# An adaptive layer-norm block on 8 cores: two small loads move behind ScalarE's rounding of the first piece of Wk

## The chip, the cores and the metric

One Trainium2 chip, all 8 cores (two dies of four: cores 0 to 3 and 4 to 7). Each core takes one sample of the batch and runs the same program; the cores exchange nothing. The metric is the device time of the slowest core in microseconds (us).

## The reference, cut to what is computed

```python
mod = (silu(c) @ wmod).reshape(8, 6, 1, 512)        # sa, ca, ga, sb, cb, gb of each sample
ga, gb = sign(ga) * max(|ga|, 0.25), sign(gb) * max(|gb|, 0.25)
h = layernorm(x) * (1 + ca) + sa                    # x: 8 samples x 2048 rows x 512
x = x + ga * attention(h)      # 16 heads' scale, windows of 128 keys every 64 rows, averaged; Wq Wk Wv Wo
h = layernorm(x) * (1 + cb) + sb
x = x + gb * (h @ W.T + b + h @ (up_aux @ (lora_up @ (lora_down @ down_aux))).T)
```

The scores are taken over all 512 columns, so q and k need not be made separately: `(h Wq + bq)(h Wk + bk)^T` is `h (Wq Wk^T) h^T` and terms of the biases. Everything is float32; a product is made of three float32r matmuls, high x high, high x low and low x high, of values split into a rounded part and the rest.

## The kernel before, in words

A core has 16 tiles of 128 rows. The program is written out by hand for each engine (SyncE, TensorE, ScalarE, VectorE, GpSimd), with semaphores between them; each engine's order is the order of its code. Ahead of the loop over tiles stands a set-up, and in its first 20 us lies the change.

**Loads.** SyncE issues Wk's first piece, Wq's first piece (L244, 256 KB each, with a semaphore each), then the pieces 1 to 3 of Wq and Wk together (L246, 512 KB each), then the rows of the modulation CA (`stage<-wmodT`, 1 MB), four tiles of x, and later Wv and Wo, the modulations SA, GA, GB, CB and SB, each when its buffer is free. ScalarE issues two small loads from its own queue: `c_col` (L611, 128 x 4 floats, 2 KB) and `bias_c` (L612, 128 x 12 floats, 6 KB).

**ScalarE.** After those two issues it waits for a constant of GpSimd's and runs one Exp on a spare column (L615, which brings in the table). `split_qk(j)` waits for the piece j of Wk and rounds it, then that of Wq (L560, tile `uT<-x_sb`). Then:

```python
split_qk(0)
act.wait_ge(in_c, 16)
act.activation(e_col[:], c_col[:], ACT.Exp, scale=-1.0).then_inc(e_made, 1)   # L618
act.wait_ge(silu_step, 3)
repeat(silu_rep, silu_c[:]).then_inc(silu_rep_made, 1)                       # L564
split_qk(1)
```

and the pieces 2 and 3, the copy of silu's row out of PSUM, and the repeated bias columns (L564, `v_sb<-bias_c`), which are the first reader of `bias_c`. VectorE subtracts the rounded part from each piece as it comes (L753, `uT`), and between the pieces 0 and 1 makes silu(c) of `e_col` in three small operations (L853 to L857).

**TensorE.** It runs 20 matmuls on the identity to warm up (L343), then for each piece j the 12 matmuls of `M = Wq Wk^T` into four banks (L305 to L307); each piece needs both low parts (`wk_lo`, `wq_lo`). Behind piece 0 it waits for `silu_rep_made` and transposes silu(c) into a row (L361). M, the bias rows, Wv with Wo, and the first tiles' transposes follow.

**VectorE's modulations** (L810) multiply each landed `wmodT` load by silu's row and sum it: CA, SA, GA, GB, CB, SB; the load of GA waits for CA's products, that of GB for SA's, that of CB for GB's, since `stage` holds two of them.

**The loop** over the 16 tiles then runs attention and feed-forward on all engines.

Of the kernel before, what the change touches and what calls it, by code (L numbers as in the profile page):

```python
# [30 lines left out]
def adaln_block_program(nc, x, wq_wk, wv_wo, wmodT, wT, bias_cols, bo, b, down_cols, down_aux, up_cols,  # L31
# [20 lines left out]
    with ExitStack() as ctx:  # L52
        def sb(name, shape, dt=F32):
            return ctx.enter_context(nc.sbuf_tensor(name, shape, dt))

        def sem(name):
            return ctx.enter_context(nc.semaphore(name))
# [35 lines left out]
        bias_c = sb("bias_c", [P, 3, CH])  # L93
# [4 lines left out]
        c_col, e_col, silu_c = [sb(n, [P, CH]) for n in ("c_col", "e_col", "silu_c")]  # L98
# [53 lines left out]
        in_c, in_bias, in_lora, in_up, in_down, in_bo, in_b, in_wt, x_out = [  # L152
            sem(n) for n in ("in_c", "in_bias", "in_lora", "in_up", "in_down", "in_bo", "in_b", "in_wt", "x_out")]
# [80 lines left out]
        with nc.Block() as block:  # L234
# [323 lines left out]
            def _(act):  # L558
                def high(dst, src, made):
                    act.activation(dst, src, ACT.Copy).then_inc(made, 1)  # L560
# [44 lines left out]
                def split_qk(j):  # L605

                    for w in (1, 0):
                        act.wait_ge(in_qk[j] if j else in_first[w], 16)
                        high(uT[:, HI, w, j, :], qk_raw[:, j, w, :], qk_hi)

                act.dma_start(c_col[:], c_cols).then_inc(in_c, 16)  # L611
                act.dma_start(bias_c[:], bias_cols).then_inc(in_bias, 16)  # L612

                act.wait_ge(pool_init, 1)
                act.activation(act_spare[:], minus_half[:, 0:1], ACT.Exp)  # L615
# [587 lines left out]
```

## Time and profile before

| | |
|---|---|
| three runs | 265.41 us median (264.61, 265.41, 277.41) |
| the profiled execution's own time | 264.42 us |
| its span on the slowest core (core 4) | 262.6 us |
| spans of the eight cores | 259.5, 262.3, 260.4, 262.1, 262.6, 260.2, 262.4, 260.0 us |
| busy on core 4 | PE 247.3 us (94%), DVE 202.2 (77%), ACT 146.9 (56%), POOL 79.7 (30%) |

The time is a launch's, the span runs from the first to the last instruction of the slowest core; 1.8 us lie around it. Times in rows are counted from the start of a core's own span. PE is TensorE's matmuls, DVE VectorE, ACT ScalarE, POOL GpSimd; SPq and ACTq are the issuing of loads from SyncE's and ScalarE's queues.

### The profile page before, as it was taken

Reading aid. Unit: us, or ns where it says so; the run is one execution under the profiler, and the core shown is the slowest. Engines: PE = TensorE matmul, PEld = TensorE weight load, DVE = VectorE, ACT = ScalarE, POOL = GpSimd, SP = SyncE. Lnnn points to the kernel's source line nnn. Section 1 sums busy time; section 2 is a strip of 40 time slices with the busy share of each in tenths; the row PEclk is TensorE's granted clock in tenths of the full one; section 3 lists DMA queues with packets and bytes.
Section 4 is the critical chain, followed back from the end, with each engine's and each line's share of the span. In section 5 each row is a group of like instructions: output and inputs, shape, how many; then the busy total and the mean of one; then the engine's idle time right before and its main releaser. Section 6 shows DMA issues by size and latency. Waiting matters only on the chain.

```text
span 262.6 us, 3838 instructions; the slowest of 8 cores (259.5 to 262.6 us)
## 1 busy us (share of the span) xinstructions
PE 247.3 (94%) x1244; PEld 199.5 (76%) x1244; DVE 202.2 (77%) x538; ACT 146.9 (56%) x393; POOL 79.7 (30%) x86
## 2 busy tenths in 40 slices
PE   7899999859979699999999999999999999999984
PEld 7787555548658488888888888888888887888864
DVE  1489478697989897979797979867586867886764
ACT  3545766897656564747465574746354346446422
POOL 2011001351494672405050504304040422432220
PEclk9999999999999979999999999999999999999999
DMA  6999985624160011010101010110101010110012
GB/s 119 314 317 330 317 244 177 200 82 160 46 194 2 1 40 40 4 40 1 42 1 40 0 42 0 40 41 4 40 0 42 0 40 0 40 44 35 5 42 80
DMA packets 10679, 21.06 MB, mean 80 GB/s; under 512 B 1294, under 2 KB 1550, under 8 KB 10660
## 3 DMA queue, kind: packets, MB, share of 16 engines
q1 hardware_dynamic: 10372, 20.82, 24.8%
q8 instruction: 10, 0.16, 0.3%
q14 instruction: 9, 0.07, 0.1%
q10 hardware_dynamic: 288, 0.01, 0.1%
HBM read 16.63 MB, written 4.19 MB: 79 GB/s over the span
## 4 chain that ended last, share of the span: by engine, by line
PE 71%; DVE 15%; ACT 5%; DMA 5%; issue 2%; POOL 0%; DVEq 0%; SPq 0%; ACTq 0%
PE bank_o L305 5%; PE bank_o L307 5%; PE bank_o L306 5%; PE bank_v L305 5%; PE bank_v L306 5%; PE bank_v L307 5%; DVE stage L810 5%; PE bank_s L305 3%; PE bank_s L307 3%; PE bank_s L306 3%; PE bank_t L509 3%; PE bank_y L305 3%; PE bank_y L307 3%; DMA x_sb<-wq_wk 3%; PE bank_y L306 3%; DMA stage<-wmodT 3%
## 5 line engine op out<-in xcount | busy, mean ns | idle before, releaser
L569 ACT ACTIVATE bank_t<-bank_t,modc 128x128 f32<-128x128 f32 x116 | 42.8, 433 | 2.3 <-PE bank_t L317 1.5
L735 ACT ACTIVATE soft<-bank_s,neg_max 64x128 f32<-64x128 f32 x64 | 22.7, 357 | 30.0 <-DVE neg_max L1019 29.8
L1152 POOL TENSOR_TENSOR x_sb<-x_sb,r_row 128x512 f32<-128x512 f32 x16 | 20.7, 1294 | 47.1 <-DVE kap L983 47.0
L305 PE MATMUL bank_v<-vo_w,hT 128*128 128x512 f32 x68 | 26.7, 393 | 0.0
L306 PE MATMUL bank_v<-vo_w,hT 128*128 128x512 f32 x68 | 26.6, 392 | 0.0
L307 PE MATMUL bank_v<-vo_w,hT 128*128 128x512 f32 x68 | 26.5, 390 | 0.0
L305 PE MATMUL bank_o<-ff_w,h2T 128*128 128x512 f32 x60 | 23.8, 396 | 0.9 <-DVE h2T L753 0.9
L560 ACT ACTIVATE pT<-bank_s 128x256 fp32r<-128x256 f32 x16 | 6.1, 381 | 32.5 <-PE bank_s L484 32.5
L307 PE MATMUL bank_o<-ff_w,h2T 128*128 128x512 f32 x60 | 23.4, 390 | 0.0
L306 PE MATMUL bank_o<-ff_w,h2T 128*128 128x512 f32 x60 | 23.4, 389 | 0.0
L1157 POOL TENSOR_TENSOR x_sb<-x_sb,r_row 128x512 f32<-128x512 f32 x16 | 20.6, 1290 | 4.4 <-DVE n L1050 4.4
L305 PE MATMUL bank_s<-hT,uT 128*128 128x256 f32 x64 | 19.1, 299 | 0.0
L810 DVE CUSTOM_DVE_ANT_0 stage<-stage,r_row 128x512 f32<-128x512 f32 x24 | 17.4, 772 | 1.4 <-DMA stage<-wmodT 1.4
L306 PE MATMUL bank_s<-hT,uT 128*128 128x256 f32 x64 | 18.2, 285 | 0.0
L307 PE MATMUL bank_s<-hT,uT 128*128 128x256 f32 x64 | 18.2, 285 | 0.0
L1079 POOL TENSOR_TENSOR rstd<-ve,minus_half 128x1 f32<-128x1 f32 x8 | 4.6, 574 | 42.7 <-DVE ve L761 42.7
L305 PE MATMUL bank_y<-v_sb,pT 128*128 128x512 f32 (+1 forms) x32 | 13.8, 430 | 2.2 <-DVE pT L753 2.2
L1161 POOL TENSOR_TENSOR rstd<-ve,minus_half 128x1 f32<-128x1 f32 x16 | 8.8, 551 | 22.8 <-DVE ve L761 22.8
L307 PEld LDWEIGHTS bank_v<-vo_w,hT 128*128 128x128 f32 x68 | 12.8, 188 | 2.8
L305 PEld LDWEIGHTS bank_v<-vo_w,hT 128*128 128x128 f32 x68 | 12.8, 188 | 2.5 <-DVE v_sb L753 0.3
L306 PEld LDWEIGHTS bank_v<-vo_w,hT 128*128 128x128 f32 x68 | 12.8, 188 | 2.1
L983 DVE CUSTOM_DVE_ANT_0 junk<-x_sb,z_row,kap 128x512 f32<-128x512 f32 x16 | 13.9, 868 | 0.6
(238 smaller groups left out, 683.5 us busy)
## 6 DMA issues: line engine op xcount, KB each, us to landing
stage<-wmodT SPq DMA_DIRECT2D x6, 1024.0 KB, 12.8
x_sb<-x SPq DMA_DIRECT2D x16, 256.0 KB, 8.4
out<-x_sb SPq DMA_DIRECT2D x15, 256.0 KB, 2.0
x_sb<-wv_wo SPq DMA_DIRECT2D x4, 512.0 KB, 13.5
x_sb<-wq_wk SPq DMA_DIRECT2D x3, 512.0 KB, 9.7
stage<-wT SPq DMA_DIRECT2D x1, 1024.0 KB, 7.6
x_sb<-wq_wk SPq DMA_DIRECT2D x2, 256.0 KB, 5.1
r_row<-bo SPq DMA_DIRECT2D x1, 256.0 KB, 3.9
```

The costliest lines, as they stand in the source:

```text
L305: pe.matmul(o, left(HI), right(HI), start=start, stop=False)
L306: pe.matmul(o, left(HI), right(LO), start=False, stop=False)
L307: return pe.matmul(o, left(LO), right(HI), start=False, stop=stop)
L509: last = pe.transpose(o[:, chunk(k)], n2[:, chunk(k)], ident[:])
L560: act.activation(dst, src, ACT.Copy).then_inc(made, 1)
L569: last = act.activation(bank[:, chunk(k)], bank[:, chunk(k)], ACT.Identity, bias=modc[:, bias, k:k + 1], scale=modc[:, scale, k:k + 1])
L735: last = act.activation(dst[rows, keys], scores[rows, keys], ACT.Exp, bias=neg_max[rows, half + w:half + w + 1], scale=SCALE, accum_out=su ...
L810: dve.tensor_tensor_reduce(src[:, k, :], src[:, k, :], silu_row[:], 1.0, 0.0, ALU.mult, ALU.add, modc[:, kind, k:k + 1]).then_inc(mod_made, 1)
L983: dve.tensor_tensor_reduce(junk[:], x_sb[:, t, :], z_row[:], rstd1[:, t:t + 1], kap_0[:], ALU.mult, ALU.add, kap[:, t:t + 1]).then_inc(kap ...
L1152: pool.tensor_tensor(xt, xt, r1_row[:], ALU.add).then_inc(r1_added, 1)
L1157: pool.tensor_tensor(xt, xt, r2_row[:], ALU.add).then_inc(r2_added, 1)
L1161: pool.tensor_tensor(rstd2[:], ve2[:], minus_half[:, 0:1], ALU.pow).then_inc(rstd2_made, 1)
```

## The change

ScalarE's two issues leave the head of its program. They are made inside `split_qk`, for piece 0, between the rounding of Wk's piece and the wait for Wq's. Nothing else is changed: the same loads, the same waits on `in_c` and `in_bias`, the same sizes.

```diff
@@ -607,9 +607,9 @@
                     for w in (1, 0):
                         act.wait_ge(in_qk[j] if j else in_first[w], 16)
                         high(uT[:, HI, w, j, :], qk_raw[:, j, w, :], qk_hi)
-
-                act.dma_start(c_col[:], c_cols).then_inc(in_c, 16)
-                act.dma_start(bias_c[:], bias_cols).then_inc(in_bias, 16)
+                        if j == 0 and w == 1:
+                            act.dma_start(c_col[:], c_cols).then_inc(in_c, 16)
+                            act.dma_start(bias_c[:], bias_cols).then_inc(in_bias, 16)
 
                 act.wait_ge(pool_init, 1)
                 act.activation(act_spare[:], minus_half[:, 0:1], ACT.Exp)
```

## Rows read from the trace of the kernel before

**Rows 1.** The page, core 4: parts 3 and 4, the small queue and the chain.

```profile
q10 hardware_dynamic: 288, 0.01, 0.1%
...
PE 71%; DVE 15%; ACT 5%; DMA 5%; issue 2%; POOL 0%; DVEq 0%; SPq 0%; ACTq 0%
```

**Rows 2.** Spans of three cores and their mean granted clock.

```profile
core 3: 262.1 us, clock 0.987
core 4: 262.6 us, clock 0.993
core 5: 260.2 us, clock 0.992
```

**Rows 3.** Chain that ended last, core 4: start us, us, what.

```profile
1.17 6.96 DMA x_sb<-wq_wk
...
45.61 6.60 DMA stage<-wmodT
```

**Rows 4.** The same view of core 3.

```profile
3.32 13.08 DMA stage<-wmodT
```

**Rows 5.** ScalarE in order of time, core 4: start us, us, engine, line, operation.

```profile
0.74 0.42 ACTq L611 DMA_DIRECT2D c_col<-c_cols  x1
1.19 0.45 ACTq L612 DMA_DIRECT2D bias_c<-bias_cols  x1
...
4.04 0.63 ACT L560 ACTIVATE uT<-x_sb 128x512 fp32r<-128x512 f32 x1 [0.88 <-DMA x_sb<-wq_wk]
8.15 0.63 ACT L560 ACTIVATE uT<-x_sb 128x512 fp32r<-128x512 f32 x1 [3.49 <-DMA x_sb<-wq_wk]
8.69 0.19 ACT L618 ACTIVATE e_col<-c_col 128x4 f32<-128x4 f32 x1
10.03 0.63 ACT L564 ACTIVATE junk<-silu_c 128x512 f32<-128x512 f32 x1 [1.15 <-DVE silu_c L857]
10.57 2.39 ACT L560 ACTIVATE uT<-x_sb 128x512 fp32r<-128x512 f32 x4
...
14.78 0.71 ACT L564 ACTIVATE v_sb<-bias_c 128x256 fp32r<-128x256 f32 x2
```

**Rows 6.** VectorE in order of time, core 4, window 11 to 12.6 us.

```profile
11.21 1.95 DVE L753 TENSOR_TENSOR uT<-x_sb,uT 128x512 fp32r<-128x512 f32 x3 [1.22 <-ACT uT L560]
```

**Rows 7.** TensorE in order of time, core 4, pieces 0 and 1.

```profile
9.56 0.50 PE L305 MATMUL bank_s<-uT 128*128 128x512 f32 x1 [0.99 <-DVE uT L753]
...
12.43 0.60 PE L361 MATMUL bank_t<-ident,junk 128*128 128x128 f32 x4
12.79 0.48 PE L305 MATMUL bank_s<-uT 128*128 128x512 f32 x1
```

**Rows 8.** ScalarE in order of time, core 5.

```profile
3.41 1.32 ACT L560 ACTIVATE uT<-x_sb 128x512 fp32r<-128x512 f32 x2 [0.25 <-DMA x_sb<-wq_wk]
4.63 0.19 ACT L618 ACTIVATE e_col<-c_col 128x4 f32<-128x4 f32 x1
```

**Rows 9.** TensorE in order of time, core 5.

```profile
1.53 7.28 PE L343 MATMUL bank_v<-ident 128*128 128x128 f32 x40 [1.53 <-POOL ident L1095]
...
11.76 0.48 PE L305 MATMUL bank_s<-uT 128*128 128x512 f32 x1
```

**Rows 10.** DMA issues of core 4: KB, median us from issue to landing.

```profile
c_col<-c_cols ACTq DMA_DIRECT2D x1, 2.0 KB, 3.4
bias_c<-bias_cols ACTq DMA_DIRECT2D x1, 6.0 KB, 7.1
```

**Rows 11.** The same view of core 5.

```profile
c_col<-c_cols ACTq DMA_DIRECT2D x1, 2.0 KB, 2.8
```

**Rows 12.** Stretches of core 4: last three columns are granted clock, DMA share, GB/s.

```profile
4.00:6.00 2.00, 2.00 (x12) 2.00 (x11) 0.69 (x1) 0.63 (x1) 0.00 (x0) 1.00 0.42 95
6.00:8.00 2.00, 2.00 (x18) 2.00 (x18) 0.00 (x0) 0.00 (x0) 0.00 (x0) 1.00 0.97 251
...
90.00:100.00 10.00, 9.13 (x43) 7.64 (x42) 8.98 (x21) 7.79 (x24) 6.91 (x7) 0.83 0.10 26
```

## Prediction

> **What bounds the kernel now.** The time is that of the slowest core, so I read the spans of the cores first. They fall into two groups: core 4 ends at 262.6 us and core 3 at 262.1, core 5 already at 260.2 [rows 2]; cores 1 and 6 stand with core 4, cores 0, 2 and 7 with core 5. Only what moves the late group moves the time. The page's chain says that TensorE sets 71% of the span and loads 5% [rows 1], but the change touches the first 15 us only, so the head of the chain decides. On core 4 it begins with the load of Wq's first piece, 6.96 us from 1.17 on [rows 3], and goes through ScalarE's rounding at 8.15 [rows 5], VectorE's subtraction, and TensorE's first matmul at 9.56, before which TensorE stood idle for 0.99 us [rows 7]. From there it runs over TensorE, ScalarE and VectorE without a load until the modulation CB, at 45.61 [rows 3]: a delay of TensorE's work on M on this core has nothing to absorb it ahead of the loop. On core 3 the chain begins elsewhere, with the load of the modulation CA, 13.08 us from 3.32 on [rows 4]: such a core has some room in the work on M.
>
> The loads themselves show what parts the two groups. On core 4 ScalarE finds Wk's piece at 4.04 and Wq's not before 8.15, having waited 3.49 us [rows 5]. On core 5 both are rounded in one go from 3.41 on [rows 8]. Between 4 and 6 us the loads of core 4 move 95 GB/s, from 6 to 8 us 251 again [rows 12]: there is a dip, and on the late cores it catches the end of Wq's piece.
>
> **The change, part by part.**
>
> *Taken from the head of ScalarE.* Two issues, 0.42 + 0.45 = 0.87 us [rows 5]. The table load and the spare Exp move up by as much, but ScalarE then waits for Wk anyway (0.88 us on core 4 [rows 5], 0.25 on core 5 [rows 8]). Worth nothing.
>
> *Put behind the rounding of Wk.* The same 0.87 us of issuing, now between 4.04 and 4.67 at the earliest and 5.5 at the latest on core 4. What is queued behind it on ScalarE is Wq's rounding, which starts at 8.15: covered by 2.6 us. On core 5 there is no such cover, Wq's rounding slips from about 4.1 to 4.9 or 5.0; but there TensorE is in its warm-up until 1.53 + 7.28 = 8.81 [rows 9], and rounding and subtraction take 1.3 us (two steps, as 8.15 to 9.56 less the gaps on core 4), so this is hidden too. If the warm-up were gone, it would cost 0.87 us. SyncE's queue isn't touched and GpSimd's issues nothing here.
>
> *The bias load.* It is issued at 4.5 to 5.1. Its slowest landing in the rows is 7.1 us [rows 10], so it lands by 12.2; its first reader starts at 14.78 [rows 5]. Nothing.
>
> *The load of c.* This one counts. Before, it was issued at 0.74 and landed 3.4 us later, at 4.1 [rows 5, 10], long before the Exp of `e_col` at 8.69. Now it is issued at 4.04 (if the queue issues while the rounding runs) to 4.67 (if it waits for its end). The trace shows no small load issued in the dip. Its landing lies between the quickest, 2.8 us [rows 11], and the slowest, 7.1 us, the bias load, which fell into the dip on this very core [rows 10]: from 4.04 + 2.8 = 6.8 to 4.67 + 7.1 = 11.8. The bias load landed at 1.19 + 7.1 = 8.3, together with Wq's piece. The load of c comes 3 us behind it, into the same dip, and each of its packets takes turns with those of the big pieces once they flow again at 251 GB/s [rows 12]. I take the row of the bias load as nearest and put c shortly behind it, at 9.2. The Exp then starts at 9.2 in place of 8.69: 0.5 us late.
>
> *Who waits for that.* ScalarE is held at `in_c`, behind it stand the repeat of silu(c) (10.03) and the rounding of piece 1 (10.57) [rows 5], and VectorE's subtraction of piece 1 and then TensorE. The two subtractions that TensorE needs start at 11.21; three starts fall before 12.6, so they follow at some 0.61 us, and the second ends at 11.21 + 0.61 + 0.69 = 12.5 [rows 6]. TensorE takes piece 1 at 12.79 [rows 7]: 0.3 us of slack. TensorE's own wait for the repeat has more, 12.43 against 10.03 + 0.63 = 10.66 [rows 5, 7]. So 0.5 us less 0.3 is left, 0.2, and as the chain runs on without a load it reaches the end. From both sides: with c at 6.8 the cost is nothing, with c at 11.8 it is 3.1 - 0.3 = 2.8 us.
>
> *The queue made free.* The small queue's 288 packets took 0.1% of the span of 16 engines, some 0.26 us on each [rows 1]. Taken out of the way of Wk and Wq this brings these in 0 to 0.26 us sooner; but piece 1 waits for c in the forecast, so it gives nothing back. If c were in time it would, up to 0.26.
>
> *The early cores.* Core 5 now has its Exp at 4.63 [rows 8] and takes piece 1 at 11.76 [rows 9]. With c at 9.2 its repeat starts at 10.5 (8.69 to 10.03 on core 4), the rounding of piece 1 at 11.1, and the subtraction ends at 13.0 (10.57 to 12.5 on core 4), so TensorE takes piece 1 1.3 us late. That makes 261.5 of 260.2 at most, still under core 4. The cover that the early cores lose costs nothing while the late ones are late.
>
> *Beside the trace.* The trace shows that c and the bias load took 3.4 and 7.1 us on core 4, one ahead of and one in the dip [rows 10, 12]. The Trainium skill ("DMA: Bandwidth & Descriptors", section "Latency and other measured facts") says that an access to HBM takes 0.2 us on average and 2 us at high load, and that the fixed cost of a load grows with it. By that rule this change is wrong-headed, as it moves a load that was issued on idle memory to the busiest moment; as an estimate from that page, c's landing takes 1.8 us more than its 3.4, which is 4.7 + 5.2 = 9.9 and 0.9 us of delay in place of 0.2. The rows allow either.
>
> **The sum.** 0.2, with a tenth for the coarser grain of waits: +0.3 us. The profiled execution took 264.42 us, so 264.7 on its own scale. The undisturbed times shown are 264.42, 264.61 and 265.41, mean 264.8; on that scale I forecast **265.1 us**.
>
> **The rivals.**
>
> *Wq escapes the dip (faster).* The late cores miss it by little: their Wk comes at 4.04, that of core 5 at 3.41 [rows 5, 8]. If the 0.26 us freed on the engines lets Wq's last packets through ahead of it, core 4 becomes like core 5: 262.6 - 260.2 = 2.4 us at most, less what the late c costs the early cores (1.3), so 1 to 2.4 us: 262.4 to 263.8, say 263.0. For it: nothing else in the trace separates the groups. Against it: the gap in Wk's arrival is 0.6 us and the freed time at most 0.26, and all of four late cores must escape.
>
> *All hidden (same).* c lands by 8.7 to 9.0 and the change costs nothing: 264.8, or 264.5 with the freed queue. For it: the slack of 0.3 us and a landing of 3.4 us ahead of the dip. A change that did nothing of what it says, because the queue of ScalarE issued the loads at the same time as before, would give the same number; against that stands that an issue follows the code's order behind a wait for Wk.
>
> *c is caught in full (slower).* The price is the bias load's 7.1 us, which c now pays itself: it lands at up to 11.8, ScalarE stands 3.1 us at `in_c`, TensorE runs dry before piece 1, and 2.8 us reach the end, 267.4 to 267.6. It decides from the point where c lands later than 8.69 + 0.3 = 9.0; at 11.8 all other cores are late as well. If TensorE's granted clock fell behind such a gap as it did to 0.83 from 90 to 100 us [rows 12], 10 x 0.17 = 1.7 us more; but the 0.99 us of idle at 8.6 were followed by 1.00.
>
> **How the numbers follow.** The forecast (c some tenths late, 264.8 to 265.8) 0.47; all hidden 0.22, the issue not moved in effect 0.02; Wq escapes 0.14; c caught in full 0.15. The range reaches down to the 262.9 of the escape and up to 267.4 of the full catch. A change under 2%, 5.3 us, is about what a measurement of this kernel can't tell from none: below 259.5 no case reaches but by accident, 0.01; above 270.1 only a full catch with the lost clock and more, 0.03; the rest, 0.96, is within 2%.
>
> **What would show it.** On core 4 or whichever is last: the issue of c at 4.0 to 4.7, its landing time in the issues' view, the start of the Exp (9.2 by the forecast, 8.7 if hidden, 11.8 if caught), ScalarE's wait before the Exp put down to the load of c, and TensorE's first matmul of piece 1 (13.0 by the forecast against 12.79). Whether Wq's rounding still stands at 7.4 to 8.2 on the late cores or at 4 to 5 tells the escape. The prediction is wrong if the dip moves or is caused by the small loads themselves, or if a later load makes up for the delay.

## The result and the profile after

The changed kernel takes 270.16 us (median of four, 268.99 to 270.59) against 265.01 us before (264.61 to 265.41 in three of its four executions): ratio **1.0205**, 95% interval 1.0167 to 1.0244. By that ratio it is slower by 5.4 us, outside the predicted range. That it is slower is clear; whether it is slower by more than 2% isn't, as the interval reaches from below to above. In a part of the runs below one die's cores had a lower granted clock from start to end, whatever the kernel; where that leaves a kernel without an undisturbed time, it is compared by the mean span of its undisturbed cores (mean clock above 0.97) against those of the kernel before on the same chip.

The profiled execution took 270.24 us, its span on the slowest core, now core 0, is 268.4 us. No group of early cores is left; the earliest is core 3:

```profile
core 0: 268.4 us, clock 0.979
...
core 2: 266.9 us, clock 0.980
core 3: 265.0 us, clock 0.986
```

To be seen here, beside the spans: the mean granted clock fell to between 0.979 and 0.986, from the 0.987 to 0.993 of [rows 2]. That is a trail of its own.

ScalarE in order of time, core 0 (start us, us, engine, line, operation, in brackets the idle time before and what ended it), which answers to [rows 5]:

```profile
3.75 0.63 ACT L560 ACTIVATE uT<-x_sb 128x512 fp32r<-128x512 f32 x1 [1.52 <-DMA x_sb<-wq_wk]
3.76 0.38 ACTq L611 DMA_DIRECT2D c_col<-c_cols  x1
4.18 1.17 ACTq L612 DMA_DIRECT2D bias_c<-bias_cols  x1
5.88 0.63 ACT L560 ACTIVATE uT<-x_sb 128x512 fp32r<-128x512 f32 x1 [1.50 <-DMA x_sb<-wq_wk]
12.58 0.20 ACT L618 ACTIVATE e_col<-c_col 128x4 f32<-128x4 f32 x1 [6.07 <-DMA c_col<-c_cols]
13.43 0.63 ACT L564 ACTIVATE junk<-silu_c 128x512 f32<-128x512 f32 x1 [0.64 <-DVE silu_c L857]
13.96 2.17 ACT L560 ACTIVATE uT<-x_sb 128x512 fp32r<-128x512 f32 x4
```

The issue stands where the change puts it, and it doesn't wait for the rounding to end (3.76 against 3.75). Then ScalarE waits 6.07 us for c, with nothing to do, and rounds piece 1 at 13.96 in place of 10.57. The issues' view of the same core, against [rows 10, 11]:

```profile
c_col<-c_cols ACTq DMA_DIRECT2D x1, 2.0 KB, 8.8
bias_c<-bias_cols ACTq DMA_DIRECT2D x1, 6.0 KB, 10.3
```

2 KB took 8.8 us to land, where they had taken 2.8 to 3.8. TensorE on core 0, against [rows 7, 9]:

```profile
1.53 6.23 PE L343 MATMUL bank_v<-ident 128*128 128x128 f32 x40 [1.53 <-POOL ident L1095]
7.52 0.48 PE L305 MATMUL bank_s<-uT 128*128 128x512 f32 x1
...
14.11 0.66 PE L361 MATMUL bank_t<-ident,junk 128*128 128x128 f32 x4 [3.58 <-ACT junk L564]
15.96 0.80 PE L305 MATMUL bank_s<-uT 128*128 128x512 f32 x1 [1.19 <-DVE uT L753]
16.55 0.63 PE L306 MATMUL bank_s<-uT 128*128 128x512 f32 x1
16.98 0.63 PE L307 MATMUL bank_s<-uT 128*128 128x512 f32 x1
...
21.95 0.40 PE L307 MATMUL bank_s<-uT 128*128 128x512 f32 x1
```

Piece 0 starts at 7.52 (7.80 on this core before), then TensorE is idle for 3.58 and once more for 1.19 us. Behind that a matmul takes 0.63 us, where it took 0.39, until 21.7. The stretches of core 0 tell why; the last three columns are granted clock, DMA share and GB/s:

```profile
0.00:8.00 8.00, 6.47 (x42) 6.43 (x43) 1.38 (x2) 2.75 (x4) 1.36 (x9) 1.00 0.74 184
8.00:16.00 8.00, 3.23 (x16) 2.18 (x15) 1.90 (x6) 2.78 (x6) 0.00 (x0) 0.93 0.91 264
16.00:24.00 8.00, 8.00 (x23) 6.34 (x24) 5.70 (x20) 2.27 (x6) 1.74 (x2) 0.64 1.01 329
24.00:40.00 16.00, 16.00 (x77) 10.72 (x75) 9.38 (x29) 10.19 (x20) 1.03 (x1) 1.00 0.86 276
```

From 16 to 24 us the granted clock is 0.64: for most of it the lower of the two levels, 1.2 in place of 2.4 GHz. Step by step matmuls follow each other at 0.43 us there (16.55, 16.98), and at 0.23 us in piece 0 and again behind 22 us.

The chain that ended last, core 0, against [rows 3] (start us, us, what):

```profile
0.74 2.99 DMA x_sb<-wq_wk
3.76 8.80 DMA c_col<-c_cols
...
51.51 6.77 DMA stage<-wmodT
```

Its head is no longer Wq's load but Wk's, and then for 8.80 us the load of c. The load of CB starts 5.9 us later than on the slowest core before (45.61), and the span is 5.8 us longer (268.4 against 262.6): what is lost in M reaches the end nearly whole.

The starts of the pieces on TensorE and of the first bias matmul behind M, as means over the eight cores, split the loss (us):

| | Exp of c | piece 0 | piece 1 | piece 2 | M done | span |
|---|---|---|---|---|---|---|
| before | 6.5 | 8.62 | 11.83 | 14.68 | 20.11 | 261.2 |
| after | 12.5 | 8.23 | 15.90 | 20.90 | 26.40 | 267.2 |

Piece 1 comes 4.1 us later, and it takes 5.0 us in place of 2.85, which is 2.15 us more at the lower clock: together 6.2 of the 6.3 us at M's end, and 6.0 of them are left in the span.

### The profile page after: what moved, and what is told of

Same layout as the page of the kernel before. It is cut to its first block, busy times and chain, and to the rows that moved or that the text cites. A ratio compares the mean times of both kernels' runs of the same rounds, so it can differ in the third digit from the quotient of the medians.

```text
span 268.4 us, 3838 instructions; the slowest of 8 cores (265.0 to 268.4 us)
## 1 busy us (share of the span) xinstructions
PE 249.4 (93%) x1244; PEld 200.2 (75%) x1244; DVE 202.0 (75%) x538; ACT 146.7 (55%) x393; POOL 80.1 (30%) x86
## 2 busy tenths in 40 slices
DMA packets 10679, 21.06 MB, mean 78 GB/s; under 512 B 1294, under 2 KB 1550, under 8 KB 10660
## 4 chain that ended last, share of the span: by engine, by line
PE 69%; DVE 15%; DMA 7%; ACT 5%; issue 2%; POOL 0%; DVEq 0%; ACTq 0%
PE bank_o L305 5%; PE bank_o L307 5%; PE bank_o L306 5%; PE bank_v L305 5%; PE bank_v L306 5%; PE bank_v L307 5%; DVE stage L810 4%; DMA c_col<-c_cols 3%; PE bank_s L305 3%; PE bank_s L307 3%; PE bank_y L305 3%; PE bank_s L306 3%; PE bank_t L509 3%; PE bank_y L307 3%; PE bank_y L306 3%; DMA stage<-wmodT 3%
## 6 DMA issues: line engine op xcount, KB each, us to landing
stage<-wmodT SPq DMA_DIRECT2D x6, 1024.0 KB, 10.3
```

## The experiments

Two questions: is the whole loss the wait for c, and why does a load of 2 KB take 8.8 us? Every edit is to the changed kernel, unless it says otherwise.

**Which of the two loads.** One alone is moved, the other stays at the head:

```diff
+                act.dma_start(c_col[:], c_cols).then_inc(in_c, 16)          # e1: at the head again
                         if j == 0 and w == 1:
-                            act.dma_start(c_col[:], c_cols).then_inc(in_c, 16)
                             act.dma_start(bias_c[:], bias_cols).then_inc(in_bias, 16)
```

> Only the bias load goes behind the rounding of Wk; the load of c stays at the head. Theory A (the whole loss is ScalarE's wait for c, which stands behind the big loads already issued): c lands at about 4 us and the Exp is at 8 to 9 us as before; the bias load lands at about 13, ahead of its first reader at 14.8; ratio to the kernel before 0.99 to 1.005. Rival (any small load issued in the middle of the big ones disturbs these or ScalarE, whichever it is): about half of the loss, ratio 1.01.

> Only the load of c goes behind the rounding of Wk; the bias load stays at the head. Theory A: all of the loss, c lands at 11.5 to 13 us, TensorE idle for 3 to 4 us behind piece 0, granted clock at its lower level for some 5 us behind that, ratio 1.018 to 1.022. Rival (both loads count): ratio 1.01.

With the bias load moved alone the undisturbed cores end at 260.9 us in the mean, before at 260.8 (20 and 30 cores). On core 5 (the issues' view):

```profile
c_col<-c_cols ACTq DMA_DIRECT2D x1, 2.0 KB, 3.8
bias_c<-bias_cols ACTq DMA_DIRECT2D x1, 6.0 KB, 7.9
```

The bias load is late as well, but 4.35 + 7.9 = 12.3 is ahead of its first reader, at 13.75 there. With c moved alone the mean is 266.6 against 260.8, ratio 1.022, and on core 7 ScalarE reads:

```profile
3.58 0.34 ACTq L611 DMA_DIRECT2D c_col<-c_cols  x1
...
12.86 0.21 ACT L618 ACTIVATE e_col<-c_col 128x4 f32<-128x4 f32 x1 [7.99 <-DMA c_col<-c_cols]
```

So c is all of it and the bias load nothing. The rival of two shares falls.

**The wait without the late load.** The kernel before, with only a wait added:

```diff
                 act.wait_ge(in_c, 16)
+                act.wait_ge(in_qk[3], 16)
                 act.activation(e_col[:], c_col[:], ACT.Exp, scale=-1.0)...
```

> The kernel before, both small loads at the head, but ScalarE waits for the landing of piece 3 (11.5 to 13 us) as well ahead of the Exp of silu. c lands at about 4 us and the big loads are untouched; only the wait in ScalarE's order is there. If this wait is the whole cause: TensorE idle behind piece 0 for 3 to 4 us, the lower clock behind it, ratio 1.017 to 1.025. If half of the loss or more comes from the loads themselves: ratio under 1.01.

Ratio 1.0249 (1.0200 to 1.0298), 270.81 us; the undisturbed cores end at 266.2 in the mean against 260.7. Here c landed 2.8 to 3.9 us from its issue, but the Exp stood at 11.3 to 13.3 us. Core 1, ScalarE, TensorE and a stretch:

```profile
13.03 0.20 ACT L619 ACTIVATE e_col<-c_col 128x4 f32<-128x4 f32 x1 [5.27 <-DMA x_sb<-wq_wk]
```

```profile
14.56 0.66 PE L361 MATMUL bank_t<-ident,junk 128*128 128x128 f32 x4 [3.00 <-ACT junk L564]
16.41 0.79 PE L305 MATMUL bank_s<-uT 128*128 128x512 f32 x1 [1.19 <-DVE uT L754]
```

```profile
16.00:24.00 8.00, 7.59 (x21) 6.00 (x22) 6.16 (x21) 2.72 (x7) 1.75 (x2) 0.61 1.01 338
```

On this core idle times, clock and delay are those of the changed kernel, with both small loads early. Over the eight cores of the profiled execution M is done at 25.45 us, 1 us sooner than in the changed kernel, as the clock didn't fall on all of them: on cores 2 and 4, idle for 2.06 and 1.17 us behind piece 0, it stayed at 1.00 and piece 1 took 2.9 us. ScalarE's place in line is a sufficient cause; with 5.5 us of span lost by it alone, next to nothing is left for disturbed big loads.

**The late load without the wait.** Exp, the small operations and the repeat go behind the rounding of piece 3, TensorE's transposes of silu behind piece 1. The same order in the kernel before is the control. ScalarE's part of the edit:

```diff
                 split_qk(0)
+                split_qk(1)
+                split_qk(2)
+                split_qk(3)
                 act.wait_ge(in_c, 16)
                 act.activation(e_col[:], c_col[:], ACT.Exp, scale=-1.0).then_inc(e_made, 1)
                 act.wait_ge(silu_step, 3)
                 repeat(silu_rep, silu_c[:]).then_inc(silu_rep_made, 1)
-                split_qk(1)
-                split_qk(2)
-                split_qk(3)
```

> The changed kernel, with the wait for c, the Exp, the three small operations and the repeat placed behind the rounding of piece 3, on ScalarE and VectorE, and TensorE's transposes of silu behind piece 1. c lands as late as ever, at 11.5 to 13 us, but nothing of M is held by it. Theory A (the loss is what stands in line behind the wait for c on ScalarE): all of it comes back, ratio 0.997 to 1.005, no idle time of TensorE behind piece 0 and no lower clock. Rival (late small loads also harm the big ones): 1.005 to 1.015.

> The same order of silu put into the kernel before, c at the head of ScalarE: the control for the run above. On the late cores ScalarE rounds piece 1 some 1.9 us sooner, but TensorE is busy with piece 0 until 12.8 anyway: ratio 0.995 to 1.003.

| | c lands, from issue | M done | undisturbed cores' span | undisturbed time |
|---|---|---|---|---|
| changed, silu last | 7.8 to 9.7 us | 21.99 | 262.3 | 266.77 |
| before, silu last | 2.8 to 3.4 us | 21.20 | 262.0 | 266.32 |
| before, same chip | | | 260.9 | 263.45 to 264.79 |

Both forecasts missed. The control costs 1.1 us of span by the order itself, as TensorE now waits for silu behind piece 1. The changed kernel comes to 1.009 of the kernel before, above its range and inside that of the rival; only the control shows that most of this is the order. On core 4 of the changed one:

```profile
13.79 0.19 ACT L621 ACTIVATE e_col<-c_col 128x4 f32<-128x4 f32 x1
```

```profile
15.89 0.66 PE L361 MATMUL bank_t<-ident,junk 128*128 128x128 f32 x4 [1.76 <-ACT junk L564]
```

ScalarE no longer waits for c (no bracket, as on all eight cores). Against its control a load of c that comes as late as ever costs 0.3 us of span, where it had cost some 6. That is under what a time shows, so the claim rests on the spans. It is not quite all of it: M is done 0.8 us later than in the control, and on cores 3 and 5, where TensorE stood for 2.58 and 2.17 us behind piece 1, the clock from 16 to 24 us fell to 0.79.

**The clock's share.** TensorE fills its idle time behind piece 0 with 18 matmuls whose result nobody reads (the trace has two records for each):

```diff
                     if j == 0:
-
+                        keep_warm(bank_v, 18)
                         pe.wait_ge(silu_rep_made, 1)
```

> The changed kernel, with 18 matmuls on the identity more on TensorE behind piece 0, ahead of its wait for the repeated silu: they fill the idle time, compute nothing and write a bank that is free. c lands as late as in the changed kernel. Theory A2 (5.4 us of loss are two parts, some 3 us by which piece 1 comes later and some 2.6 us that 13 matmuls take longer at the lower clock, 0.43 against 0.23 us a step): granted clock 1.00 from 16 to 24 us, 2 to 2.8 us are won back, ratio to the kernel before 1.008 to 1.013. Rival (the lower clock hides behind other waits): ratio 1.02.

Core 1, TensorE and a stretch:

```profile
10.36 4.18 PE L343 MATMUL bank_v<-ident 128*128 128x128 f32 x36
14.65 0.66 PE L361 MATMUL bank_t<-ident,junk 128*128 128x128 f32 x4
16.50 0.50 PE L305 MATMUL bank_s<-uT 128*128 128x512 f32 x1 [1.19 <-DVE uT L753]
```

```profile
16.00:24.00 8.00, 7.50 (x33) 6.19 (x34) 6.61 (x22) 3.75 (x9) 1.74 (x2) 1.00 1.00 323
```

The clock stays at 1.00 and piece 1 takes 2.88 us again. Spans fall from 266.7 to 264.8 us; the one undisturbed time, 268.08, is 3.7 us over the 264.41 of before (ratio 1.014, a little above what was forecast). 1.9 us are won back, a little under the forecast's 2 to 2.8; the table's 2.15, less 0.4 us by which piece 1 came later here, would be 1.75. The rival, a lower clock that hides, falls.

How long TensorE stood doesn't settle alone whether the clock falls. Over the undisturbed cores of the changed kernel, e2, e5 and e11 it fell on all 19 that were idle for 2.1 us or more behind piece 0 (granted 0.60 to 0.84 from 16 to 24 us), but on only 3 of the 11 that were idle for 0.75 to 2.06 us (0.88 and 0.89); the other 8 stayed at 1.00.

**Why c is late.** The issue is put at three moments, and SyncE's big loads are put ahead of it or behind. e3 is the kernel before with both issues behind the spare Exp in the code; as the issue doesn't wait for that Exp to run, c goes out at 1.57 us, with 0.5 MB ahead of it, and not at 2.0 with 1 MB as I had expected. The others make SyncE wait:

```diff
+                sp.wait_ge(in_c, 16)             # e4: pieces 1 to 3 and the rest, behind c's landing
+                sp.wait_ge(qk_hi, 1)             # e9: the same, behind the rounding of Wk only
                 for j in range(1, CH):
+                    if j == 2: sp.wait_ge(qk_hi, 1)      # e10: piece 1 ahead of c, 2 and 3 behind
                     sp.dma_start(qk_raw[:, j], qk_t[j]).then_inc(in_qk[j], 16)
+                sp.wait_ge(in_c, 16)             # e5: the load of CA and the rest, behind c's landing
                 load_mod(CA, stage[:, 0])
```

> Both small loads are issued behind the spare Exp, at about 2.0 us: 1.3 us later than before, 1.7 to 2 us sooner than in the changed kernel, with 1 MB of the big loads issued ahead in place of 2 MB or more. Theory A (c lands when the big loads issued ahead of it have gone out): landing at 6 to 8 us, Exp at 8 to 9 on the late cores, ratio 1.00 to 1.005. Rival B (what makes c late is that it is issued into the dip from 4 to 6 us): 2.8 to 3.4 us from issue to landing, so about 5 us, ratio 1.00. The landing tells them apart, not the time.

> The changed kernel, with SyncE waiting for c's landing before it issues the pieces 1 to 3 and all that follows. Theory A: only Wk's and Wq's first pieces (0.5 MB) are issued ahead of c, so it lands 2 to 3.5 us from its issue, at 6 to 7.5 us. Rival B (a time of slow memory from 4 to 6 us whatever is issued): 7 us or more from issue to landing. The time itself is no test: the big loads are 4 to 5 us late, so 268 to 272 us.

> The changed kernel, with SyncE waiting for c's landing before it issues the load of CA and what follows; the pieces 1 to 3 are issued as before. If it is the pieces 1 to 3 (1.5 MB, issued ahead of c) that c stands behind: c still lands late, at 10.5 to 12.5 us, a little sooner than the 11.6 to 13.2 of the changed kernel, since nothing then mixes with its own packets. If it is CA's 1 MB: c lands at 7 us or sooner. The time is no test, as CA comes late.

> The changed kernel, with SyncE waiting for the rounding of Wk's piece before it issues the pieces 1 to 3 and all that follows: the same big loads are in flight while c is, but they are issued behind it. Theory A (c stands behind what was issued ahead of it, whatever queue that came from): c lands 2 to 3.5 us from its issue, at 6 to 7.5 us. Rival C (traffic: the small packets take turns with whatever big ones are there): 6 us or more from issue to landing. Time: the big loads are up to 3 us late, 263.5 to 267 us.

> The same, but with piece 1 issued ahead of c as before and only the pieces 2 and 3 and the rest behind the rounding of Wk: 1 MB ahead of c in place of 0.5 or 2 MB. Theory A: a landing between those of the two, 3.5 to 6 us from issue. Rival C: as with all pieces ahead, 7 us or more.

Ranges over the eight cores of each profiled execution; "gone out" is what the packet records of the trace count on SyncE's queue when c's first packet starts (1 MB is 1024 KB here):

| | c issued, us | issued ahead of it | gone out by c's first packet | issue to landing, us | Exp, us | undisturbed span |
|---|---|---|---|---|---|---|
| before | 0.74 | 0.25 MB, at the same time | 0.02 to 0.07 MB | 2.8 to 3.8 | 4.6 to 8.7 | 260.8 |
| e3 | 1.57 | 0.5 MB | 0.38 to 0.49 | 4.9 to 7.5 | 6.8 to 9.1 | 260.7 |
| e4 | 3.4 to 4.0 | 0.5 MB, none behind | 0.48 to 0.50 | 1.6 to 2.5 | 5.7 to 6.4 | 262.6 |
| e9 | 3.4 to 4.1 | 0.5 MB | 0.47 to 0.50 | 1.6 to 3.3 | 5.4 to 6.8 | 262.2 |
| e10 | 3.4 to 4.1 | 1 MB | 0.70 to 0.91 | 4.3 to 5.7 | 7.8 to 9.1 | 261.1 |
| e5 | 3.4 to 4.2 | 2 MB | 1.42 to 1.75 | 7.5 to 8.3 | 11.0 to 12.2 | 264.9 |
| after | 3.5 to 4.1 | 2 MB and CA's | 1.44 to 1.71 | 7.6 to 9.4 | 11.6 to 13.2 | 266.7 |

Core 0 of e9, then core 0 of e10, ScalarE; the issue is within half a microsecond of the same moment in both:

```profile
3.45 0.38 ACTq L612 DMA_DIRECT2D c_col<-c_cols  x1
...
6.77 0.21 ACT L619 ACTIVATE e_col<-c_col 128x4 f32<-128x4 f32 x1 [1.78 <-DMA c_col<-c_cols]
```

```profile
3.87 0.38 ACTq L613 DMA_DIRECT2D c_col<-c_cols  x1
...
8.41 0.20 ACT L620 ACTIVATE e_col<-c_col 128x4 f32<-128x4 f32 x1 [1.34 <-DMA c_col<-c_cols]
```

And core 1 of e5, where only the pieces stand ahead of c:

```profile
11.04 0.21 ACT L619 ACTIVATE e_col<-c_col 128x4 f32<-128x4 f32 x1 [5.76 <-DMA c_col<-c_cols]
```

What follows. The moment of the issue isn't it: at the same 3.4 to 4.1 us c takes 1.6 to 3.3, 4.3 to 5.7 or 7.6 to 9.4 us, by what SyncE issued ahead of it. A slow time of the memory from 4 to 6 us isn't it either, as e4 and e9 issue c at its start and get it in 1.6 to 3.3 us. The 1.5 MB of the pieces 1 to 3 are what it stands behind, since holding CA back takes only 0.9 us off the mean (7.8 against 8.7). c's first packet starts when all but 0.6 MB or less of the pieces issued ahead has gone out. CA's 1 MB is no part of that: its issue starts at 3.06, ahead of c's, but c doesn't wait for it to go out. The turn-taking of packets that I had counted on sets in only then: on core 0 of the changed kernel, by the same packet records, 5.5 us pass between c's issue and its first packet (4.7 to 5.5 on the eight cores), and some 3 us between its first and its last (2.3 to 4.1). e9 has a weakness: the pieces were issued behind c, but nearly all of their packets came when c's were out, so it doesn't show c among flowing big packets that were issued later. e3 comes nearest to that (4.9 to 7.5 us with 0.5 MB ahead and 2.5 MB behind): c's first packet starts 1.9 to 2.5 us from the issue, and 2.0 to 5.0 us pass from the first to the last, against 0.8 to 1.3 in the kernel before. Taking turns costs as much there as standing behind.

The bias load of e9 shows that the order isn't simply that in which the issues start. Core 1, ScalarE and the issues' view:

```profile
4.28 0.92 ACTq L613 DMA_DIRECT2D bias_c<-bias_cols  x1
```

```profile
bias_c<-bias_cols ACTq DMA_DIRECT2D x1, 6.0 KB, 7.3
```

Its issue starts 0.2 us ahead of SyncE's issue of piece 1 (4.51) but takes 0.92 us, and its first packet comes at 8.4 us, with 0.4 MB of the pieces out by then. Core 7 is the same (7.1 us); core 2 has 5.8, the other five 2.6 to 3.2 us.

The times agree with the 9.0 us of the prediction. e3 and e10 have their Exp at up to 9.1 us and lose nothing (264.11 and 264.26 us; 264.37 us). e4, forecast at 268 to 272 us, lost 1.8 us of span (265.59 us) and only 0.3 of it by M's end, which leaves most of it to the big loads held back. e5 lost 4 us (268.30), and M was done 4.0 us later. None beats the kernel before by what can be measured; that is the better of the two kernels, and e3 and e10 equal it.

What in the hardware keeps the small load behind is open. The Trainium skill ("DMA: Bandwidth & Descriptors", section "Queues, rings and completion order") says that each DMA engine goes round the queues that have work, a packet at a time; by that, as an estimate, c's eight packets per engine would have started 1.4 to 1.9 us from their issue, as in the kernel before. In the changed kernel not one started for 4.7 us or more. If they were in their queue by then, the trace differs from the rule and the measurement decides; whether they were isn't to be seen in the trace. The Trainium skill ("DMA: Bandwidth & Descriptors", section "Issuing engines are not separate DMA queues") says that issuing from a second engine saves only the time of issuing, and with that e3, e10 and the changed kernel agree: ScalarE's queue gave c no way past the pieces that SyncE had issued.

## Why the prediction was wrong

**Where the chain's head lies, and that the late cores decide:** right for the kernel before. For the changed one the groups are gone, since c is late on all eight cores.

**The issues taken from the head:** right, nothing gained (ScalarE waited 1.52 us for Wk instead of 0.88).

**The issues behind Wk's rounding:** mis-sized but hidden. They took 0.38 + 1.17 = 1.55 us on core 0 in place of 0.87, as the second one got stuck; the warm-up covered it, piece 0 started at 8.23 in the mean, before at 8.62.

**The bias load:** landed later than its bound (up to 4.18 + 10.3 = 14.5 us), and costs nothing, as e1 shows.

**The load of c:** this is the step that failed. I put its landing at 9.2 us, between bounds of 6.8 and 11.8; it was 11.6 to 13.2. The upper bound was the bias load's 7.1 us, taken as the worst that could happen to a small load, with the dip as the reason. But that load had been issued when SyncE had issued next to nothing. I reasoned from what memory does at the moment of the issue and counted on turns with the big packets, and never counted the bytes issued ahead: 2 MB at 0.25 to 0.3 MB a microsecond (the 251 GB/s of [rows 12]), 7 to 8 us from the first packets at some 2 us on. Worked that way, from SyncE's five issues of Wk and Wq, which end at 3.0 to 3.5 us in the kernel before, c's packets would have been put at 9 to 10 us. They started at 8.4 to 9.2, and the turns among the big packets came on top.

**Who waits, and the slack:** right. The point of 9.0 us held in e3 and e10, piece 1 followed the Exp, and no load absorbed the delay: 5.9 us on the slowest core at M's end (26.98 against 21.06) are the span's 5.8.

**The clock:** seen, priced at 1.7 us as a surcharge of the rival, and set aside on one row, an idle time of 0.99 us that had been followed by 1.00. The idle time here was 3.58 and 1.19 us, and the lower level cost 2.15 us. It belonged to every case in which TensorE stands for 3 us: on no undisturbed core of these runs that stood for 2.1 us or more in M did the clock stay up.

**The freed queue and the escape of Wq:** Wq's rounding started at 5.4 to 7.3 us on all cores where it had been 4 to 8.2; a gain on the latest cores that c's delay made worthless. The dip itself stayed (126 GB/s from 4 to 6 us on core 0, 119 on that core before), so the small loads aren't its cause.

**The rivals:** "c is caught in full" was the mechanism, with 0.15; its 2.8 us and the clock's 1.7 make 269.3 of 264.8, against 270.16 measured. By e2, e11 and e7 its way from the late c to the end is shown, not argued; its reason for the lateness, the dip, was as wrong as the forecast's. My range ended at its price without the clock. The estimate by the latency at high load in the Trainium skill ("DMA: Bandwidth & Descriptors", section "Latency and other measured facts"), 5.2 us from issue to landing, put c at 9.9, nearer than my 9.2, and was still 3.6 us short of core 0's 8.8.

## What to carry to other kernels

The lateness of a small load is estimated from the bytes issued ahead of it, on the other queue too, divided by the rate at which they go out, not from the moment or from its size; the turns with what comes behind it are added (2 to 5 us in e3). What the first wait of an in-order engine needs is issued first. Before a load is moved behind something "since there is time until it is read", look at what is queued behind its reader on that engine: here the rounding of piece 1 was, and the same lateness cost 0.3 us when that was out of the line. And an idle time of 2 to 4 us on TensorE wasn't paid once: the matmuls behind it ran at half clock for some 5 us and added half as much again.

## What the runs showed of the hardware beyond that

- An issue on ScalarE's queue starts with the rounding ahead of it, not at its end (3.76 and 3.75 us). The next one can be held: 0.38 us for c, but 0.79 to 1.73 us for the bias load on the eight cores, where it took 0.45 at the head; on cores 2 and 4 this was what held Wq's rounding.
- With SyncE's pieces held until c had landed, 0.5 MB ahead and nothing behind, c took 1.6 to 2.5 us: less than at the head of the program (2.8 to 3.8).
- All loads behind the first two some 4 us later (e4) cost 1.8 us of span: less than half of the delay reaches the end, where the 6.0 us by which the Exp came later in the changed kernel cost 6.0 us.
